# Macaron network on 8 cores: order of the four streams' steps, 99 constants' matmuls, input and router 2 loads, third slot chunk of 128 rows

**Profile.** How to read it: one execution, slowest core, us unless ns; L and a number is a source line. 1 busy time by engine, 2 the same in 40 slices (tenths; PEclk the granted TensorE clock), 3 DMA queues, 4 the chain that set the end, 5 groups by cost and what they waited for, 6 DMA issues and landing times.

```text
span 348.6 us, 6651 instructions; the slowest of 8 cores (343.1 to 348.6 us)
## 1 busy us (share of the span) xinstructions
PE 313.7 (90%) x2448; PEld 247.4 (71%) x2448; DVE 215.2 (62%) x625; ACT 183.2 (53%) x392; POOL 97.1 (28%) x217
## 2 busy tenths in 40 slices
PE   2699988999888999999999979998969698999995
PEld 1589877997846454554799968987858375665695
DVE  2757676347778885634667476337778536154685
ACT  2544521433557546788836223251244968789731
POOL 4101134002430224346200124001168744641000
PEclk9999996999889999999999999996989879899999
DMA  6990000000000000000000000000000000000001
GB/s 167 321 315 36 3 0 2 0 2 2 0 2 0 2 0 3 0 2 2 1 2 2 0 2 0 3 1 0 2 0 0 3 2 1 2 1 2 2 17 46
DMA packets 3216, 8.24 MB, mean 24 GB/s; under 512 B 240, under 2 KB 2416, under 8 KB 2800
## 3 DMA queue, kind: packets, MB, share of 16 engines
q1 hardware_dynamic: 3184, 7.81, 7.3%
HBM read 7.28 MB, written 0.52 MB: 22 GB/s over the span
## 4 chain that ended last, share of the span: by engine, by line
PE 74%; DVE 10%; ACT 5%; POOL 5%; issue 3%; DMA 1%; SPq 0%; DVEq 0%; ACTq 0%; POOLq 0%
PE psum L542 7%; PE psum L545 6%; PE psum L543 6%; PE psum L643 6%; PE psum L655 5%; PE psum L726 5%; PE psum L780 5%; PE psum L912 4%; PE psum L681 4%; PE psum L764 3%; PE psum L522 3%; PE psum L895 3%; PE psum L530 3%; PE psum L831 2%; DVE big_r L1561 2%
## 5 line engine op out<-in xcount | busy, mean ns | idle before, releaser
L1213 POOL TENSOR_TENSOR rstd<-var_eps,minus_half 128x2 f32<-128x2 f32 (+1 forms) x24 | 18.2, 759 | 124.7 <-DVE var_eps L1335 124.6
L1561 DVE TENSOR_REDUCE big_r<-psum 128x4 fp32r<-128x1024 f32 x32 | 38.1, 1223 | 12.9 <-PE psum L733 12.8
L542 PE MATMUL psum<-big_r,rW_halves 128*128 128x256 f32 x128 | 38.2, 299 | 3.2 <-DVE rW_halves L1392 3.2
L545 PE MATMUL psum<-big_r,rW_halves 128*128 128x256 f32 x128 | 37.0, 289 | 0.0
L543 PE MATMUL psum<-big_r,rW_halves 128*128 128x256 f32 x128 | 36.9, 289 | 0.0
L542 PEld LDWEIGHTS psum<-big_r,rW_halves 128*128 128x128 f32 x128 | 25.4, 199 | 4.3 <-DVE rW_halves L1392 3.5
L726 PE MATMUL psum<-kT_r,qT_r 128*128 128x512 f32 x64 | 24.2, 462 | 1.8 <-ACT xnT L935 1.2
L543 PEld LDWEIGHTS psum<-big_r,rW_halves 128*128 128x128 f32 x128 | 25.4, 198 | 0.0
L545 PEld LDWEIGHTS psum<-big_r,rW_halves 128*128 128x128 f32 x128 | 25.3, 198 | 0.0
L1354 DVE TENSOR_SCALAR xn<-x,mean_var,rstd 128x128 f32<-128x128 f32 x48 | 18.3, 479 | 10.4 <-POOL rstd L1213 10.4
L643 PE MATMUL psum<-kT,w_expert 128*128 128x160 f32 x128 | 21.7, 323 | 1.6 <-ACT kT L1008 0.8
(11 more groups left out here) (215 smaller groups left out, 834.5 us busy)
## 6 DMA issues: line engine op xcount, KB each, us to landing
w_expert<-w_expert_dram SPq DMA_DIRECT2D x2, 2048.0 KB, 18.5
kT<-w_router_dram SPq DMA_DIRECT2D x1, 1024.0 KB, 7.9
qT<-w_quantised_dram SPq DMA_DIRECT2D x1, 576.0 KB, 23.5
w_dense<-w_dense_dram SPq DMA_DIRECT2D x1, 544.0 KB, 21.8
x<-x_dram SPq DMA_DIRECT2D x4, 128.0 KB, 8.9
out_dram<-x SPq DMA_DIRECT2D x4, 128.0 KB, 1.9
kT<-w_router_dram SPq DMA_DIRECT2D x1, 256.0 KB, 4.7
w_small<-w_small_dram SPq DMA_DIRECT2D x1, 105.5 KB, 5.0
```

Source lines behind the costliest of these rows:

```text
L542: pe.matmul(o, weights[0], high, start=start, stop=False)
L545: return pe.matmul(o, weights[0], low, start=False, stop=stop)
L1213: pool.tensor_tensor(rstd[s][:, 0:rows, :], var_eps[s][:, 0:rows, :], minus_half[:, 0:rows, :], ALU.pow) \
L1561: dve.tensor_reduce(qs[s][:, t, 4 * m:4 * m + 4, USED:USED + 1], cols("row_max", s, n, 0, 0, 2 * PSF).rearrange("p (g k) -> p g k", g=KV), ...
```

**Old kernel.**

- median of 3 runs: 348.33 us (347.94 to 349.03)
- profiled execution: its own time; span of its slowest core: 350.4 us; 348.6 us
- spans of the eight cores: 343.1 to 348.6 us
- TensorE matmuls busy: 313.7 us (90%), 2448 matmuls
- TensorE weight loads busy: 247.4 us (71%)
- VectorE busy: 215.2 us (62%)
- ScalarE busy: 183.2 us (53%)
- GpSimd busy: 97.1 us (28%)
- chain of waits that ended last: TensorE 74%, VectorE 10%, ScalarE 5%, GpSimd 5%, issue 3%, DMA 1%

**Computes.**

```python
x = x + 0.5 * _L0_ffn_ref(_layernorm(x), ...)    # MoE: router of 3 layers (128-512-512-8), top 2 of 8 experts,
                                                 # capacity = int(256 / 8 * 1.25) = 40 slots each
x = x + _L0_attn_ref(_layernorm(x), ...)         # window attention, 16 query heads, 4 key heads, +-128 keys
x = x + 0.5 * _L0_ffn_ref(_layernorm(x), ...)    # the same MoE again
x = x + 0.5 * _L1_ffn_ref(_layernorm(x), ...)                # gated: silu(x wg) * (x wu), 384 wide, then wd (int8 values)
x = x + _L1_attn_ref(_layernorm(x), ...)                     # resonance: tanh of cosine similarity, gates on queries and keys
x = x + 0.5 * _L1_ffn_ref(_layernorm(x), ...)
```

```python
h = relu(x @ rW1 + rb1); h = relu(h @ rW2 + rb2)
scales = softmax(h @ rW3 + rb3); topk_scales, topk_experts = top_k(scales, 2)
dispatched = the tokens in their slots, (8 experts, 40 slots, 128)
hh = relu(dispatched @ eW1 + eb1); eout = hh @ eW2 + eb2
out = sum over the two of topk_scales * eout at the token's slots
```

**Modification.** The order of the streams' steps is another one in all three stretches (MERGE). A table, EXTRA, puts 99 matmuls of a 128x128 tile of ones with 512 columns of ones ahead of 53 of the steps; each writes to a PSUM bank of the step that follows, which overwrites it, and stands behind that step's wait for its bank, but ahead of its waits for data. AT_START, the number of those ahead of everything, is 0. The third slot chunk now covers slots 192 to 319 in 128 rows; its first 64 rows repeat slots of the second chunk, and the experts' output there is set to zero. The x of streams 1 to 3 comes in one transfer ahead of router 2, whose weights come in two halves, with a semaphore each. x and the output have a layout in DRAM in which a partition's data of a stream lie together. Left out below are semaphores that were merged or renumbered (k_zero into pads_set).

```diff
-CHUNKS = [(c, min(P, SLOTS - c)) for c in range(0, SLOTS, P)]
+CHUNKS = [(min(c, SLOTS - P), P) for c in range(0, SLOTS, P)]
+REPEATED = len(CHUNKS) * P - SLOTS
...
-    ("0040044212104002012301322220310311120012323122133130033123313123"),
-    ("024410022021014320213303120000310310030220101013011011010331213100311333012321132231323120302201"
-     "3003123112203122323021330210023023122132011002333301320112331212002322323212213"),
-    ("101101010101130130023031103312210133111102321310300120032220002032110033202331223331113203322003"
-     "022333220232122320321212"),
+    ("0040303444312200002310233312212230203221332200111310011331211132"),
+    ("404200322021110240231031320000310310030110202011011011003130031313312330112321332112233120322310"
+     "2210003311220132230231032313000231122321132013002331120311203232321122332200322"),
+    ("101101303101011010030311203313101223112113113003120021032200202032000313223310223230321001133322"
+     "323320320232122320321212"),
 )
+
+AT_START = 0
+EXTRA = {("norm_t", 0, 0): 7, ("router1", 0, 0): 1, ("norm_t", 3, 0): 6, ("logits_sum", 2, 0): 1,
+         ("prefix", 1, 0): 2, ("prefix", 3, 0): 2, ("dispatch", 3, 0): 2, ("experts", 0, 0): 1,
+         ("slots", 2, 0): 3, ("combine", 0, 0): 1, ("qkv", 2, 0): 1, ("stack_t", 0, 0): 3,
+         ("norm_t", 1, 1): 1, ("row_max", 0, 0): 1, ("row_max", 0, 1): 1, ("stack_t", 1, 0): 3,
+         ("heads_t", 0, 0): 1, ("project", 0, 0): 1, ("context_t", 1, 0): 1, ("project", 1, 0): 1,
+         ("heads_t", 3, 0): 1, ("norm_t", 1, 2): 1, ("prefix", 3, 1): 1, ("dispatch", 3, 1): 3,
+         ("dispatch", 2, 1): 2, ("experts", 0, 1): 1, ("slots", 1, 1): 1, ("slots", 0, 1): 2,
+         ("gate_up", 1, 0): 4, ("norm_t", 0, 3): 2, ("gate_up", 0, 0): 2, ("combine", 3, 1): 5,
+         ("slots", 2, 1): 1, ("norm_t2", 1, 0): 3, ("qkv1", 1, 0): 3, ("norm_t2", 0, 0): 3,
+         ("norm_t", 3, 3): 3, ("gate_up", 3, 0): 3, ("split1", 1, 0): 1, ("down", 3, 0): 2,
+         ("resonance", 1, 2): 2, ("norm_t", 2, 3): 1, ("split1", 0, 0): 1, ("qkv1", 3, 0): 1,
+         ("resonance", 1, 5): 1, ("resonance", 0, 1): 1, ("resonance", 0, 2): 2, ("resonance", 1, 7): 1,
+         ("gate_t", 3, 0): 1, ("resonance", 3, 0): 1, ("gate_t", 2, 0): 1, ("gate_up", 0, 1): 1,
+         ("project1", 2, 0): 1}
...
-        ones = sb("ones", [P, P])
+        ones_r = sb("ones_r", [P, P], F32R)
...
-        x = both("x", [P, NT, C])
+        x_all = sb("x", [P, STREAMS, NT, C])
+        x = [x_all[:, s] for s in range(STREAMS)]
...
-                def load_x(s):
-
-                    src = x_in[s * NB:(s + 1) * NB].rearrange("b (k p) c -> p (b k) c", p=P)
-                    sp.dma_start(x[s][:, :, :], src).then_inc(x_in_done[s], 16)
-
                 def load(pack):
 
                     tile = pack_tiles[pack]
-                    sp.dma_start(tile if pack in ("router1", "router2", "quantised") else tile[:, :], w[pack]) \
+                    sp.dma_start(tile if pack in ("router1", "quantised") else tile[:, :], w[pack]) \
                         .then_inc(pack_in[pack], 16)
 
-                load_x(0)
+                sp.dma_start(x[0], x_in[:, 0]).then_inc(x_in_done[0], 16)
                 load("router1")
                 load("small")
-                load("router2")
-                load_x(1)
-                for one in range(2, STREAMS):
-                    load_x(one)
+                sp.dma_start(x_all[:, 1:STREAMS], x_in[:, 1:STREAMS]).then_inc(x_in_done[1], 16)
+                half = HC * RH // 2
+                sp.dma_start(pack_tiles["router2"][:, 0:half], w["router2"][:, 0:half]).then_inc(pack_in["router2"], 16)
+                sp.dma_start(pack_tiles["router2"][:, half:2 * half], w["router2"][:, half:2 * half]) \
+                    .then_inc(router2_rest, 16)
                 for pack in ("expert1", "expert2", "dense", "quantised"):
                     load(pack)
                 for s in range(STREAMS):
                     wait_read(sp, "down", s, 1, 0)
-                    dst = out[s * NB:(s + 1) * NB].rearrange("b (k p) c -> p (b k) c", p=P)
-                    sp.dma_start(dst, x[s][:, :, :]).then_inc(x_out_done[s], 16)
+                    sp.dma_start(out[:, s], x[s]).then_inc(x_out_done[s], 16)
...
+                    pe.wait_ge(repeat_zero[s], n + 1)
...
+                def constants_matmuls(out, times):
+
+                    for _ in range(times):
+                        pe.matmul(out, ones_r[:, :], ones_r[:, None, :].to_broadcast([P, PSF // P, P]),
+                                  start=True, stop=True, skip_group_check=True)
+
+                pe.wait_ge(consts_done, 1)
+                constants_matmuls(cols("norm_t", 0, 0, 0, 0, PSF), AT_START)
                 pe.wait_ge(consts_done, CONSTS)
...
+                        times = EXTRA.get((step, s, n), 0)
+                        if times:
+                            first = E // EG if step == "experts" else 0
+                            wait_free(pe, step, s, n, first)
+                            constants_matmuls(cols(step, s, n, first, 0, PSF), times)
                         todo[step](s, n)
...
-                    act.wait_ge(pack_in["router2"], 16)
+                    act.wait_ge(router2_rest if n else pack_in["router2"], 16)
...
-                    m = CHUNKS[-1][1]
                     for b in range(NB):
                         wait_full(act, "slots", s, n, b)
                         act.activation(eo[s][:, b, 0:whole, :], cols("slots", s, n, b, 0, whole * P)
                                        .rearrange("p (i c) -> p i c", c=C), ACT.Copy)
-                        act.activation(eo[s][0:m, b, whole, :],
-                                       cols("slots", s, n, b, whole * P, (whole + 1) * P)[0:m, :],
+                        act.activation(eo[s][REPEATED:P, b, whole, :],
+                                       cols("slots", s, n, b, whole * P, (whole + 1) * P)[REPEATED:P, :],
                                        ACT.Copy).then_inc(read("slots", s, n, b), 1)
...
-                act.wait_ge(consts_done, 1)
+                act.wait_ge(consts_done, 2)
...
+                const(pool.memset(ones_r[:, :].bitcast(F32), 1.0))
                 const(pool.memset(resonance_bias[:, :], -2 * SHARP * THRESHOLD))
-                const(pool.memset(ones[:, :], 1.0))
...
+                    pool.memset(eo[s][0:REPEATED, :, len(CHUNKS) - 1, :], 0.0).then_inc(repeat_zero[s], 1)
...
-                        dve.wait_ge(x_in_done[s], 16)
+                        dve.wait_ge(x_in_done[min(s, 1)], 16)
...
-    shares = [np.ascontiguousarray(one) for one in np.split(x, CORES)]
+    shares = [np.ascontiguousarray(one.reshape(STREAMS, NT, P, C).transpose(2, 0, 1, 3)) for one in np.split(x, CORES)]
```

More of the change, by code:

```diff
@@ L381, in macaron_kernel @@
         x_out_done = per_stream("x_out_done")
-        x_in_done = per_stream("x_in_done")
+        x_in_done = [sem("x_in_done0"), sem("x_in_done1")]
+        router2_rest = sem("router2_rest")
         pack_in = {pack: sem(f"{pack}_in") for pack in PACKS}
@@ L408, in macaron_kernel @@
         xnT_rounded = per_stream("xnT_rounded")
-        k_zero = per_stream("k_zero")
         pads_set = per_stream("pads_set")
+        repeat_zero = per_stream("repeat_zero")
         q_high = per_stream("q_high")
@@ L719, in row_max @@
                             wait_read(pe, "stack_t", s, 0, j)
-                        pe.wait_ge(k_zero[s], 1)
+                        pe.wait_ge(pads_set[s], 7)
                     t, m = n // 4, n % 4
@@ L869, in stack1_t @@
                 def stack1_t(s, n):
-                    pe.wait_ge(pads_set[s], 8)
+                    pe.wait_ge(pads_set[s], 9)
                     pe.wait_ge(q_stacked[s], n + 1)
@@ L1136, in stack_t @@
                     if n == 0:
-                        act.wait_ge(k_zero[s], 1)
+                        act.wait_ge(pads_set[s], 7)
                         wait_full(act, "stack_t", s, n, 2)
@@ L1287, in qkv @@
                     pool.memset(ks[s][:, :, 0:KV, USED + 1:PART].bitcast(F32), 0.0).then_inc(pads_set[s], 1)
-                    pool.memset(kT[s][:, :, :].bitcast(F32), 0.0).then_inc(k_zero[s], 1)
+                    pool.memset(kT[s][:, :, :].bitcast(F32), 0.0).then_inc(pads_set[s], 1)
                 def window(s, n):
@@ L1640, in split1 @@
                     dve.wait_ge(gates_known[s], 1)
-                    dve.wait_ge(pads_set[s], 9)
+                    dve.wait_ge(pads_set[s], 10)
                     wait_full(dve, "split1", s, n, 0)
@@ L1736 @@
     r = run_bass_kernel_spmd(nc, [{"x_dram": one, **weights} for one in shares], core_ids=list(range(CORES)))
-    return np.concatenate([r.results[c]["out_dram"] for c in range(CORES)])
+    return np.concatenate([r.results[c]["out_dram"].transpose(1, 2, 0, 3).reshape(STREAMS, SEQ, C)
+                           for c in range(CORES)])
```

**Predicted.** TensorE sets the end, busy 313.7 of 348.6 us and partly at half speed. Start -4.5, later low stretches -13, exposed constants' matmuls +8, third chunk 0: -9.5 us, so 339 us, 8 times in 10 within 330 to 348 us.

**Effect.**

| | before | after |
|---|---|---|
| median | 348.22 us (347.94 to 349.03, 4 runs) | 340.06 us (339.0 to 340.93, 4 runs) |
| span of the slowest core in the profile | 348.6 us | 338.7 us |
| TensorE idle on it | 34.9 us | 21.6 us |
| mean granted clock on it | 0.944 | 0.979 |

The account below looks back on a forecast made before the run.

Parts of the forecast that it names:

- Low stretches behind the start go by two thirds, -13 us: After the start, on the slowest core: two thirds of 39 us at half speed run at full speed, 26 us becoming 13.
- The constants' matmuls cost 24 us and 8 are exposed: 99 matmuls cost 24 us; 14 lie in the start's waits, the other 85 (20 us) mostly meet idle time, 8 us exposed.
- The start, -4.5 us: Stream 3's norm and router 1 fill router 2's weight wait, 14 constants' matmuls bring the higher clock sooner: -4.5 us.
- The third chunk, 0 us: The third slot chunk's matmuls keep their number and columns, so no change in time: 0 us.

**Why the time came out as forecast, with two steps off that cancel.**

The main cause of the 8 us: the constants' matmuls keep TensorE at the higher of its two levels while most of their own time falls into waits, and a change to the third slot chunk makes the combine matmuls themselves faster. With the constants' matmuls left out, seven of eight cores ended at 338.1 to 342.2 us with clocks of 0.949 to 0.968; with them, the eight ended at 334.0 to 338.7 us with 0.979 to 1.000; the kernel before ended at 343.1 to 348.6 us with 0.944 to 0.965. In medians: 344.3 us before, 339.7 without them, 335.8 with them. So about 4 us are the net of the constants' matmuls and 4.6 us come from the rest.

**The books of the slowest core.** The span fell 9.9 us: idle time 34.9 to 21.6 us (-13.3), busy time 313.7 to 317.1 us (+3.4). Three things account for the +3.4. The 99 constants' matmuls start 0.235 us apart in the median where they stand in a row: +23.3 us. TensorE's work at the lower level fell from 45.8 us (9.7 in the first 19.8 us, 36.1 later) to 14.9 us (3.0 in the first 6.9 us, 5.4 and 6.5 in the two low stretches); half of the difference is given back, -15.4. The combines' busy time fell by 5.0. Together +2.9. The page "TensorE: Matmul & The Clock Gate" of the Trainium skill, section "Wait — 56ns, not 53.3ns?", gives 215.7 ns from start to start for 512 columns at the higher level. Here it is a little more, 0.235 us, and the sum above goes by that.

**Low stretches behind the start go by two thirds, -13 us: right, and somewhat more.** Before, the slowest core had 39 us of them (mean granted clock 0.944 over 348.6 us), in which TensorE worked for 36.1 us; after, it had 6.8 us with 6.5 of work. That gives back 14.8 us. On three other cores nothing was left (1.000, 0.999, 0.999).

**The constants' matmuls cost 24 us and 8 are exposed: right in size.** The kernels with and without them show it on one core: 8.2 us more busy time, though 28.2 us less work at the lower level had taken 14.1 us away, so they cost 22.3 us. Idle time fell 13.9 us, and 8.4 us lie on the path. Between the slowest cores before and after, where the rest of the change is in it too, it is 23.3 less 13.3, so 10.0 us. But the forecast credited it to waits at the same steps, without seeing that this depends on order and table together. With the same table on the order of before, idle fell only to 27.5 us, the clock rose to 0.964 to 0.979, and the kernel took 352.5 us, slower than before. The new order alone removed no waits (idle 34.3 us without the constants' matmuls, 33.9 before, on the same core); its worth is in making room for them at these places. Whether a table made for the old order would do as well was not tried.

**The start, -4.5 us: wrong, it is about zero for the slowest core.** The forecast had stream 3's norm and router 1 filling the wait for router 2's weights and the clock up from there on. Only the norm comes before router 2 in the new order. Router 2's first matmul comes at 14.3 to 15.1 us instead of 12.9 to 13.7. The x of streams 1 to 3 now lies ahead of its weights in the queue, which would explain it, but the loads were not tried alone. During that wait the clock was lost again on four of eight cores, the slowest among them (0.50 at 16 to 20 us). First experts: 55.1 us before, 54.3 after in the median, 56.2 and 56.6 on the slowest. Leaving out the start's 14 constants' matmuls left the time where it was (340.18 against 340.06 us, on two chips).

**The third chunk, 0 us: wrong, it is the missing term, about -6 us.** The forecast reasoned that number and columns of the matmuls stay. They do, but the chunk of 64 rows alternated with chunks of 128, and 12 combine matmuls took 2.14 us; with 128 rows throughout they take 1.33 us. Over 8 combines that is 6.5 us, or 5.0 us by the busy time of the group (17.0 to 12.0 us). It goes with the chunk and not with the order: in the order of before with the new chunk, 36 combine matmuls took 4.18 us, 0.11 us apart too. It fits the 4.6 us (medians of the cores) by which the kernel without the constants' matmuls beat the kernel before at nearly the same clocks. An estimate from it: 0.8 us over the four changes between 128 and 64 rows in a combine is 0.2 us a change, half of it at the change itself and half at the start behind it. The page "TensorEngine Tiling (Array Packing)" of the Trainium skill, section "Key Properties", says: "Changing tiling mode (not just tile) drains the TensorE"; the trace agrees in that the extra time stands at and right behind the changes of rows, 0.2 us for each. The chunk was not run by itself. So what it does to the combines is measured, and its share of the 4.6 us, against that of order and loads, is only inferred.

So the total of 339 us was met by luck: a gain at the start that did not come (4.5 us) and a gain at the chunk that was not seen (5 to 6 us) are of one size.

**What held the clock.** With one column of the stationary tile instead of 128, the 99 matmuls held 0.984 to 0.995 and the kernel took 338.15 us. So in these places the constants' matmuls need not use the whole stationary tile; what both kernels share is that they stand where TensorE would wait.

**What to carry to other kernels.**

Where TensorE bounds a kernel but its granted clock dips behind short waits, matmuls without use can pay, if they fall into waits: count what they fill (idle time before and after) against what they cost, and expect a table made for one order of steps to lose on another (352.5 against 340 us here). Look for operands of unlike row counts in one accumulation: the spacing of starts shows their cost, the number and columns of the matmuls do not. Keep the clock only where the next work really comes; at a start that waits for weights it can be lost again, as on four of eight cores here.

**What the runs showed of the hardware that was not expected.**

- Combine matmuls that alternate between 128 and 64 rows start 0.18 us apart in the mean, those of 128 rows throughout 0.11 us. The extra time stands at each change of rows (0.20 us) and at the start behind it (0.21 us).
- Matmuls with a stationary tile of 128 x 1 took nearly as long (median 397 against 444 ns from start to end) and held the granted clock (0.984 to 0.995) as well as the 128 x 128 ones (0.979 to 1.000).
- The granted-clock column reads 1.00 in the first 19.8 us of the kernel before, where the matmuls start 0.21 us apart, as at the lower level. Until the first change of level the spacing tells the level and the column does not, so mean clocks of two kernels can be compared only behind it.
- In the profile of the kernel without the constants' matmuls, TensorE on one core stayed at half speed for 44.4 us on end while it was busy all the time; why is open.
